# A two-layer graph LSTM: each partition gets 32 consecutive nodes, and the last step leaves the loop

### What does this kernel compute?

```python
def _sage_conv(x, src, wih, whh, bih, bhh, wl, bl, wr):
    n, c = x.shape                       # 4096, 128
    d = src.shape[0] // n                # 32
    msgs = x[src].reshape(n, d, c)
    aggr = _lstm_last(jnp.swapaxes(msgs, 0, 1), wih, whh, bih, bhh)   # last h of 32 steps
    return aggr @ wl.T + bl + x @ wr.T

h = relu(_sage_conv(x, src, conv1...))
x = layernorm(x + _sage_conv(h, src, conv2...))
```

### Which lines change?

Node n moves from block n/128, partition n%128 to partition n/32, block n%32. Every load and store between DRAM and the node tiles follows: `src`, `x`, `h1_rows`, `table` and `out`. A partition's part of a transfer is then one run of DRAM addresses: for a tile of `x` 2 KB in place of four times 512 B, for the second load of `src` 3584 B in place of 28 times 128 B, for a table store 4 KB in place of twice 2 KB. The runs of neighbouring partitions are apart (64 KB in the table) where the blocks of before were one region. The table's row n stays the row of node n, so the gathers are as they were, with other rows of indices.

`idx` loses its 33rd column and the copy that filled it. The loop on VectorE runs one step less, and the last step of each layer stands behind it as straight code, whose copies to `stage` read column 1. These copies are made in both layers' last steps.

```diff
-        idx = sb("idx", [P, NBLK, DEG + 1], i32)
+        idx = sb("idx", [P, NBLK, DEG], i32)
+        def nodes(rows_of):
+            return rows_of.rearrange("(p b) c -> p b c", b=NBLK)
...
-            idx_dram = src.rearrange("(b p t) -> p b t", p=P, t=DEG)
-            sp.dma_start(idx[:, 0:BPT, 0:DEG], idx_dram[:, 0:BPT, :]).then_inc(idx0_loaded, 16)
+            idx_dram = src.rearrange("(p b t) -> p b t", p=P, t=DEG)
+            sp.dma_start(idx[:, 0:BPT, :], idx_dram[:, 0:BPT, :]).then_inc(idx0_loaded, 16)
...
                 sp.dma_start(x_in[:, k * BPT:(k + 1) * BPT, :],
-                             x[k * TILE:(k + 1) * TILE, :].rearrange("(b p) c -> p b c", p=P)
-                             ).then_inc(x_loaded[k], 16)
+                             nodes(x)[:, k * BPT:(k + 1) * BPT, :]).then_inc(x_loaded[k], 16)
...
-                        sp.dma_start(h1_rows[k * TILE:(k + 1) * TILE, :].rearrange("(b p) c -> p b c", p=P),
+                        sp.dma_start(nodes(h1_rows)[:, k * BPT:(k + 1) * BPT, :],
...
-                    sp.dma_start(table[layer][m * HALF * P:(m + 1) * HALF * P, :].rearrange("(b p) g -> p b g", p=P),
+                    sp.dma_start(nodes(table[layer])[:, m * HALF:(m + 1) * HALF, :],
...
-                sp.dma_start(out[k * TILE:(k + 1) * TILE, :].rearrange("(b p) c -> p b c", p=P),
+                sp.dma_start(nodes(out)[:, k * BPT:(k + 1) * BPT, :],
...
-            def state_step(layer, t):
+            def state_step(layer, t, next_t):
...
-                    nc.vector.tensor_copy(stage[:, j, :], idx[:, j * BPT:(j + 1) * BPT, t + 1]).then_inc(staged, 1)
+                    nc.vector.tensor_copy(stage[:, j, :], idx[:, j * BPT:(j + 1) * BPT, next_t]
+                                          ).then_inc(staged, 1)
...
-                with dve.Fori(1, DEG) as t:
-                    state_step(layer, t)
+                with dve.Fori(1, DEG - 1) as t:
+                    state_step(layer, t, t + 1)
+                state_step(layer, DEG - 1, 1)
...
-                    nc.vector.tensor_copy(idx[:, :, DEG], idx[:, :, 1]).then_inc(idx_wrapped, 1)
...
-            dve.wait_ge(idx_wrapped, 1)
```

More of the change, by code:

```diff
@@ L102, in sage_lstm_resnorm_kernel @@
         idx_loaded = sem("idx_loaded")
-        idx_wrapped = sem("idx_wrapped")
         wih_loaded = sem("wih_loaded")
@@ L201, in _ @@
         def _(sp):
-            idx_dram = src.rearrange("(b p t) -> p b t", p=P, t=DEG)
-            sp.dma_start(idx[:, 0:BPT, 0:DEG], idx_dram[:, 0:BPT, :]).then_inc(idx0_loaded, 16)
+            idx_dram = src.rearrange("(p b t) -> p b t", p=P, t=DEG)
+            sp.dma_start(idx[:, 0:BPT, :], idx_dram[:, 0:BPT, :]).then_inc(idx0_loaded, 16)
             for k in range(NT):
                 sp.dma_start(x_in[:, k * BPT:(k + 1) * BPT, :],
-                             x[k * TILE:(k + 1) * TILE, :].rearrange("(b p) c -> p b c", p=P)
-                             ).then_inc(x_loaded[k], 16)
+                             nodes(x)[:, k * BPT:(k + 1) * BPT, :]).then_inc(x_loaded[k], 16)
                 if k == 1:
-                    sp.dma_start(idx[:, BPT:, 0:DEG], idx_dram[:, BPT:, :]).then_inc(idx_loaded, 16)
+                    sp.dma_start(idx[:, BPT:, :], idx_dram[:, BPT:, :]).then_inc(idx_loaded, 16)
             load_w(sp, 0, NQ, NQ, whh, later_loaded)
```

### Where does the old version spend its time?

One profiled execution on the slowest core, in us unless ns is written; L12 is line 12 of the kernel. 1 busy time (PEld: TensorE's weight loads), 2 busy tenths in 40 slices (PEclk: granted clock), 3 DMA queues, 4 the chain that ended last, 5 costly groups with the idle time before them and its releaser, 6 DMA issues.

```text
span 2650.9 us, 42486 instructions
## 1 busy us (share of the span) xinstructions
PE 2383.6 (90%) x14612; PEld 1543.6 (58%) x14612; DVE 2133.2 (80%) x3751; ACT 1482.0 (56%) x2139; POOL 1946.8 (73%) x2062
## 2 busy tenths in 40 slices
PE   7999999999999999999889999999999999999996
PEld 3655555555555555555545555555555555555554
DVE  6988888888888888888788888888888888888887
ACT  3655555555555555555545555555555555555555
POOL 6677777777777777777467777777777777777774
PEclk9999999999999999999999999999999999999998
DMA  8677777777777777777577777777777777777774
GB/s 271 190 210 210 210 210 210 210 210 209 210 210 210 209 210 210 210 210 210 153 232 210 210 210 210 210 210 210 210 210 210 210 209 210 210 210 210 210 210 119
DMA packets 191953, 550.66 MB, mean 208 GB/s; under 512 B 40256, under 2 KB 55232, under 8 KB 191936
## 3 DMA queue, kind: packets, MB, share of 16 engines
q0 software_dynamic: 160768, 524.42, 68.8%
q1 hardware_dynamic: 30352, 25.24, 3.0%
q10 hardware_dynamic: 816, 0.79, 0.1%
HBM read 529.34 MB, written 20.97 MB: 208 GB/s over the span
## 4 chain that ended last, share of the span: by engine, by line
POOL 58%; issue 35%; PE 3%; DMA 2%; DVE 1%; ACT 1%; POOLq 1%; SPq 0%; ACTq 0%; DVEq 0%
POOL rows L280 56%; POOL cg L264 2%; PE ps L342 1%; DMA rows<-table,stage 1%; PE ps L377 1%; DMA idx<-in_src 0%; DVE stage L649 0%; POOLq L274 0%; POOLq L296 0%; PE ps L437 0%; DVE stats L720 0%; PE ps L441 0%; DMA cg<-in_x,idx 0%; DVE h_hi L612 0%; DVE x_in L716 0%
## 5 line engine op out<-in xcount | busy, mean ns | idle before, releaser
L280 POOL DMA_INDIRECT rows<-table,stage x1984 | 1875.4, 945 | 615.9 <-issue 607.0
L377 PE MATMUL ps<-ident,rows 128*128 128x128 f32 x7936 | 1216.3, 276 | 221.1 <-DMA rows<-table,stage 215.3
L377 PEld LDWEIGHTS ps<-ident,rows 128*128 128x128 f32 x7936 | 953.0, 141 | 747.2 <-issue 428.3
L522 ACT ACTIVATE ps<-ps 128x1024 f32<-128x1024 f32 x496 | 500.0, 1008 | 551.2 <-PE ps L342 551.2
L342 PE MATMUL ps<-h_hi,w_hi 128*128 128x512 f16 x2032 | 771.0, 379 | 7.8 <-DVE h_lo L614 6.6
L342 PE MATMUL ps<-h_hi,w_lo 128*128 128x512 f16 x2032 | 770.9, 379 | 0.0
L342 PE MATMUL ps<-h_lo,w_hi 128*128 128x512 f16 x2032 | 770.8, 379 | 0.0
L640 DVE TENSOR_TENSOR fc<-ps,cg 128x512 f32<-128x512 f32 x496 | 342.8, 691 | 404.6 <-ACT ps L522 404.5
L492 ACT ACTIVATE tanc<-cg 128x512 f32<-128x512 f32 x512 | 323.0, 631 | 245.3 <-DVE cg L647 243.2
L528 ACT ACTIVATE ps<-ps 128x512 f32<-128x512 f32 x496 | 288.7, 582 | 248.0 <-PE ps L342 248.0
L647 DVE TENSOR_TENSOR cg<-ps,fc 128x512 f32<-128x512 f32 x496 | 343.2, 692 | 51.6
(11 more groups left out here) (73 smaller groups left out, 403.9 us busy)
## 6 DMA issues: line engine op xcount, KB each, us to landing
rows<-table,stage POOLq DMA_INDIRECT x1984, 3.7
table<-rows SPq DMA_DIRECT2D x32, 512.0 KB, 6.8
x_in<-in_x SPq DMA_DIRECT2D x8, 256.0 KB, 5.1
h_rows<-h_out SPq DMA_DIRECT2D x8, 256.0 KB, 2.3
out<-x_in SPq DMA_DIRECT2D x8, 256.0 KB, 2.3
cg<-in_x,idx POOLq DMA_INDIRECT x32, 6.1
w_in<-in_L_gnn_conv_whh SPq DMA_DIRECT2D x2, 256.0 KB
cg<-h_rows,idx POOLq DMA_INDIRECT x32, 2.7
```

The lines of the kernel that those rows point to most:

```text
L280: nc.gpsimd.indirect_dma_start(rows[:, slot, b, :], None, table[layer], bass.IndirectOffsetOnAxis(stage[:, j, b:b + 1].bitcast(u32), 0)).t ...
L377: last = nc.tensor.matmul(ps[:, bank + q, blk(b)], rows[:, slot, b, blk(q)], ident[:, :], start=b == 0, stop=False, is_transpose=True, ski ...
L522: nc.scalar.activation(ps[:, bank:bank + 2, :], ps[:, bank:bank + 2, :], ACT.Sigmoid, scale=1.0 / Z_SCALE).then_inc(fi_ready, 1)
```

### What were the times without the change?

| | before |
|---|---|
| median of 3 runs, us | 2653.77 |
| the profiled execution, us | 2652.72 |
| its span, us | 2650.9 |
| granted TensorE clock, mean | 0.994 |
| PE busy | 2383.6 us, 90% |
| VectorE busy | 2133.2 us, 80% |
| GpSimd busy | 1946.8 us, 73% |
| ScalarE busy | 1482.0 us, 56% |
| gathers of table rows, line 280 | 1984, mean 945 ns |
| DMA packets under 512 B | 40256 of 191953 |
| chain that ended last | GpSimd 58%, issue 35%, PE 3%, DMA 2% |

### What was predicted before the run?

GpSimd's gathers, 0.945 us each with 0.30 us between, were taken to pace nearly all of the span. Start 5.1, between layers 0.4, last store 0.2, less loop 0.1, gave 5.6 us: 2648.2 us, range 2645.3 to 2651.6.

### What happened to the run time?

New time over old: 0.9977, so close to no change.

The kernel after takes 2648.48 us (median of 10 runs, 2645.75 to 2649.57), the kernel before 2654.11 us (median of 10 runs, 2652.92 to 2654.69). The ratio is 0.9977, with a 95% interval of 0.9967 to 0.9986: 5.6 us faster, or 0.21%.

A forecast was written before the change was run, and what follows sets the result against it.

The forecast's parts named there:

- The start: Before the gathers: 3.5 + 0.6 + 1 us, about 5 us in all, to be gained.
- GpSimd's wait for the second index load: At the start: of 3.83 us that GpSimd idles, 3.5 us go and 0.30 us always stays.
- the first index load: At the start: the small first load of the indices may land 0.6 us sooner.
- the landing of the last gather: End of step 0: landing of 5.66 us beside table stores may shrink by 1 us.
- The step that failed: At the start: with 3584 B pieces the second index load lands before GpSimd has done its first four gathers.
- GpSimd passes the gain on whole: After the start: GpSimd, which waits 6.79 us for TensorE at 79.58 us, passes on the whole gain, about 5 us.
- the store of h1: Between the layers: this store, 2.74 us on the chain, may lose 0.4 us.
- the last store: At the end: the last store of the output may lose 0.2 us.
- the copy that stalls: Last step: the copy stalling 6.52 us is still made, GpSimd's additions still overlap it, so the stall stays.
- Leaving the loop a step early: VectorE's loop: costs little, as VectorE has slack at every tile; taken as 0.1 us.
- The way to the other side: Layer 0: table stores 64 KB apart are slower, first steps late; about 2659 us; chance 0.07 of over 0.2% slower.

### Why was the prediction right, and where its terms were not?

**The main cause.** The kernel is 5.6 us faster because the loads of the indices and of x at the start are cut in fewer pieces. With these loads and the code part alone, and every store in the old layout, it took 2648.74 us against 2653.78 us before on that chip: 5.0 of the 5.6 us (ratio 0.9981, interval 0.9972 to 0.9990). With a 33rd, unused column put back into the index tile of the changed kernel, which cuts the index loads in 128 B pieces again, it took 2650.82 us: 3.0 us under before.

**What bounds the kernel** was said rightly. Gathers of 945 ns with 0.30 us between them pace it, before and after, and what is won ahead of them is found at the end: 5.1, 3.0 and 2.6 us at the start went with 5.0, 3.0 and 2.0 us of time in the kernels with the stores put back, with the 33rd column put back, and with only the loads changed.

**The start: the sum was right, its terms were not.** The prediction took 3.5 us from GpSimd's wait for the second index load, 0.6 us from the first index load and 1 us from the landing of the last gather, 5.1 us in all. The traces show 2.0 us (3.83 to 1.81), 0.8 us (first gather at 3.26 us in place of 4.09) and 2.4 us (5.66 to 3.29), 5.2 in all.

- The step that failed: the second index load was to land before GpSimd had done its first four gathers. It took 7.5 us, not 10.2, and GpSimd still waited 1.81 us. So 28 times larger pieces gave a quarter of its time, not most of it. The probable reason is that the loads of x are in flight beside it: from 5 to 10 us the DMA engines were busy for 0.94 of the time at 344 GB/s, and the median load of x landed in 8.1 us, before in 5.1. An index load without x beside it was not tried. With the stores back in the old layout the wait was 0.93 us; it was never gone.
- The term that was too small: the last gather's landing went from 5.66 to 3.29 us. VectorE and SyncE were done with the table stores sooner: they were issued from 19.5 to 38.8 us, where before it was from 24.5 to 44.9, so the last gather had less traffic beside it: between 45 and 50 us the engines moved 55 GB/s, before 394. That the traffic is what slowed it is read from the traces, and wasn't tried alone. Of the 2.4 us the loads give most: with every store in the old layout this landing took 3.92 us. With the stores alone in the new one it took 4.74 us, one trace each.
- The two errors have opposite signs. The mechanism holds, but the hit on the total is partly luck.

**GpSimd passes the gain on whole,** it was said. In the profiled execution it passed on 4.2 of 5.2 us, since TensorE stood at 1.2 GHz from 56.3 to 59.9 us, where its matmuls were on the chain. That is seen over the traces: in the five where TensorE ran matmuls at the lower clock after the last transposes had begun, 0.5 to 1.3 us of the lead were lost up to the first gather that waits for TensorE; in the two others, where the low stretch ended before them as in the kernel before, 0.02 us. The medians fit the lead as a whole (5.6 us for 5.2, 5.0 for 5.1), but the runs of one kernel differ by 2 to 5 us, so they don't settle a single microsecond.

**Between the layers and at the end.** Foreseen were 0.4 us for the store of h1 and 0.2 us for the last store. On the chain the store of h1 went from 2.74 to 2.61 us; over all traces it took 2.71 to 2.87 us in the old layout and 2.08, 2.42 and 2.61 us in the new, 0.4 us less on average, which was the size foreseen. The median landing of both kinds went from 2.3 to 2.0 us. Of the last store nothing is seen: from the end of the copy that stalls to the end of the span it took 30.9 us before and 31.0 after. All stores in the new layout alone gave 1.4 us, with an interval from 0.15% faster to 0.03% slower.

**Leaving the loop a step early** was to cost 0.1 us. Alone, with the 32-column tile, it gave a ratio of 0.9997 (0.9988 to 1.0006): nothing that can be measured. But the prediction missed what its 32-column tile does. It took the new layout of `src` for the cause of 3584 B pieces; with that alone the kernel had all its 30352 packets and took the time of before (+0.2 us). Layout and tile are worth something only together.

**The copy that stalls** for 6.52 us in the last step stays, as said: 6.70 us after.

**The way to the other side** was that table stores to addresses 64 KB apart are slower. They aren't: their median landing was 6.8 us before, 6.7 after and 6.6 with the stores changed alone. The 2659 us given for that case is not the sum of its terms: a second 3.63 us on 2653.77 gives 2657.4, and twice 3.63 us gives 2661.0.

### What carries over to other kernels?

Count the packets of a transfer on the page before you price a new layout: a run of addresses in DRAM makes large pieces only if the tile in SBUF has no gap either, and one column of padding can undo it (here 17040 packets in place of 13200). Price small pieces by what they hold up behind them on the issuing queue, the other loads and the first stores, and not by their own landing alone. A gain ahead of a loop that one engine paces can be looked for whole at the end; that one made inside on the other engines can't is expected from the chain, and wasn't tried here.

### What did the runs show of the hardware that was not expected?

- Small pieces hold the engine that issues. With 128 B index pieces and 512 B pieces of x, six DMA issues took SyncE 10.94 us, 1.8 us each (9.7 to 11.2 us in four traces); with 2 KB pieces of x and 128 B index pieces 8.1 and 8.2 us; with both large 3.7 to 3.9 us, 0.6 us each.
- A copy of 4 elements per partition on VectorE waited behind several GpSimd instructions, not one. The timeline of the kernel after:

```profile
2605.89 9.82 POOL L305 TENSOR_TENSOR x_in<-x_in,bl 128x512 f32<-128x512 f32 x8
...
2608.96 6.78 DVE L651 COPY stage<-idx 128x4 int32<-128x4 int32 x1
```

The copy ends at 2615.74 us, just after the last of the eight additions (2615.71), each of them about 1.2 us. All 496 of these copies took 283 ns on average, the stalled one among them, and 0.16 us at the shortest. In each of the eight traces this one took 6.5 to 6.8 us and ended within 0.1 us of the last addition. The Trainium skill says in "SBUF — State Buffer", section "Who interferes with whom", that VectorE in a two-port mode and GpSimd contend for one pair of ports, that the one that comes first has it for its whole instruction, and that copies can enter such a mode. The trace agrees that the copy is blocked, and shows it blocked for more than one instruction; whether this copy is in such a mode no run shows. This stall is the same in both kernels; what leaving these copies out would give wasn't tried.
- TensorE falls to its lower level for some 3.4 to 7 us at a time in the start and between the layers, at other places from one trace to the next (worked out from the mean clock of windows of 5 us; 0.66 between 55 and 60 us in the kernel after). In the start of the kernel after, where this came behind the last transposes, about 1 us of the lead was gone at the first gather that waits for TensorE.
